# One kernel, three edits: the front of layer 0, the order of the first projections of layer 1, and the step from them into local attention

## What was changed

In the front of layer 0 the sums and the first normalization move into the last weight pass; the bf16 copy of a normalized pair is made by a casting DMA instead of ScalarE; ScalarE expands the block scales, so that the last product of a quantization reads plain bf16 rows; the projection of the scores writes four time blocks to 128 partitions and goes ahead of the last two FFN pairs; the chain behind it works on 128x512, with a small matmul (`low`) that carries the sums from block to block, and DMAs put the results back on 32 rows, for which the barrier doesn't wait. In layer 1 the order is queries, keys, values; the norm matmul trails by three halves instead of two; the bound, the buffers and the mask are set up among the value tiles; the barrier ahead of local attention is gone, and the memsets of ones are spread over its steps. Host arrays are repeated for 128 partitions; the work on `dv3`, `thd` and `wyb` moves unchanged behind the first weight pass.

```diff
-    def barrier(self, name="ph"):
+    def barrier(self, name="ph", but=()):
+        but = [t[0] for t in but]
         for s in ["te", "act", "dve", "gp"] + self.slots:
-            if self.cnt(s):
+            if self.cnt(s) and s not in but:
                 self.need("sync", (s, self.cnt(s)))
...
     mark = kb.marker()
     emit_l0_ffn(kb)
-    kb.barrier()
...
-    junk = [sb["sqd"], kb.S("junk", (128, D), BF16)]
+    junk = kb.S("junk", (128, D), BF16)
+    pwx = sb["sqd"][:].bitcast(BF16)
     dwf = kb.S("dwf", (128, 256), F32)
...
-    svec = kb.S("svec", (32, 8), F32)
-    srw = kb.S("srw", (128, 256), BF16)
+    svec = kb.S("svec", (128, 8), F32)
+    srw = kb.S("srw", (128, 8 * 224), BF16)
...
-            do("vector", lambda e: e.tensor_scalar(
+            t_w = do("vector", lambda e: e.tensor_scalar(
                 out=pwq[:], in0=amax, scalar1=0.25, scalar2=None, op0=ALU.mult))
+            need("scalar", t_w)
+            t_x = do("scalar", lambda e: e.activation(
+                pwx.rearrange("p (b k) -> p b k", k=32),
+                pwq[:].unsqueeze(2).broadcast_to([128, 64, 32]), AF.Identity,
+                bias=0.0, scale=1.0))
             t = do("vector", lambda e: e.tensor_scalar(
...
-        mul = (scl if wide else pwq[:]).unsqueeze(2).broadcast_to([128, 64, 32])
-        t = do("vector", lambda e: e.tensor_tensor(
-            out.rearrange("p (b k) -> p b k", k=32),
-            q1[:].rearrange("p (b k) -> p b k", k=32), mul, ALU.mult))
+        if wide:
+            t = do("vector", lambda e: e.tensor_tensor(
+                out.rearrange("p (b k) -> p b k", k=32),
+                q1[:].rearrange("p (b k) -> p b k", k=32),
+                scl.unsqueeze(2).broadcast_to([128, 64, 32]), ALU.mult))
+        else:
+            need("vector", t_x)
+            t = do("vector", lambda e: e.tensor_tensor(out, q1[:], pwx, ALU.mult))
         return t_free, t
...
-    t_junk = [None, None]
+    t_xnf, t_xns = [None, None], [None, None]
+    t_junk = [None]
...
         for j in range(2):
-            need("scalar", t_junk[0])
-            t_junk[0] = do("scalar", lambda e, _j=j: e.activation(
-                junk[0][:], xt[n % 3][:, _j * D:(_j + 1) * D], AF.Identity,
-                bias=0.0, scale=1.0, accum_out=L[:, _j:_j + 1]))
-            need("scalar", t_junk[1])
-            t = t_junk[1] = do("scalar", lambda e, _j=j: e.activation(
-                junk[1][:], xt[n % 3][:, _j * D:(_j + 1) * D], AF.Square,
-                bias=0.0, scale=1.0, accum_out=L[:, 2 + _j:3 + _j]))
+            for k, fn in enumerate((AF.Identity, AF.Square)):
+                need("scalar", t_junk[0])
+                t = t_junk[0] = do("scalar", lambda e, _j=j, _k=k, _f=fn: e.activation(
+                    junk[:], xt[n % 3][:, _j * D:(_j + 1) * D], _f, bias=0.0,
+                    scale=1.0, accum_out=L[:, 2 * _k + _j:2 * _k + _j + 1]))
         t_raw[p] = t
...
     def normalize(p):
         n, b, L = p + 4, p % 2, lst[:, p * 16:(p + 1) * 16]
-        need("scalar", t_stat[p], t_xnf[b])
+        need("scalar", t_stat[p], t_xnf[b], t_xns[b])
         for j in range(2):
             t_f = do("scalar", lambda e, _j=j: e.activation(
                 xnf[b][:, _j * D:(_j + 1) * D], xt[n % 3][:, _j * D:(_j + 1) * D],
                 AF.Identity, bias=L[:, 12 + _j:13 + _j],
                 scale=L[:, 10 + _j:11 + _j]))
-        need("scalar", *t_xnt[b])
-        for j in range(2):
-            t = do("scalar", lambda e, _j=j: e.activation(
-                xn_st[b][:, _j * D:(_j + 1) * D],
-                xt[n % 3][:, _j * D:(_j + 1) * D],
-                AF.Identity, bias=L[:, 12 + _j:13 + _j],
-                scale=L[:, 10 + _j:11 + _j]))
+        need("gpsimd", t_f, *t_xnt[b])
+        t = dma("gpsimd", f"s_xn{b}", lambda e: e.dma_start(
+            out=xn_st[b][:], in_=xnf[b][:]))
+        t_xns[b] = t
         if n + 3 < 4 + NP:
-            t_xt[n + 3] = load_pair(n + 3, t)
-        kb.t_xt_last = t
...
+    def first_norm():
+        shift(0)
+        normalize(0)
+        moments(1)
+    t_xq = [[None, None], [None, None]]
+    t_wq = []
+    need("vector", t_facw)
+    for n in range(4):
+        b = n % 2
+        need("vector", *t_xq[b])
+        if n == 3:
+            stats(0)
+            stats(1)
+        t_free, t_q = quant(xt[n % 3][:], xq_st[b][:], n,
+                            facw[:, n * 64:(n + 1) * 64], True, t_xt[n],
+                            (lambda: moments(0)) if n == 3 else None,
+                            first_norm if n == 3 else None)
+        if n == 3:
+            shift(1)
+        t_xt[n + 3] = load_pair(n + 3, t_free)
+        need("sync", t_q)
...
+        if n > 0:
+            continue
...
+    def project_time():
+        need("tensor", t_srw, *t_xnt[0], *t_xnt[1])
+        for k, (o, q0, w) in enumerate(((2048, 0, 512), (2560, -3, 3))):
+            for j in range(k, 4):
+                for dc in range(8):
+                    f = (lambda e, _o=o, _w=w, _d=dc, _j=j, _q=j * 512 + q0, _k=k:
+                         e.matmul(
+                             PS[:, _o:_o + _w],
+                             srw[:, _d * 224 + 96 - 32 * _j:_d * 224 + 224 - 32 * _j],
+                             xn_fm[:, _d * T + _q:_d * T + _q + _w],
+                             start=(_j == _k and _d == 0), stop=(_j == 3 and _d == 7)))
+                    t = do("tensor", f) if (j, dc) == (3, 7) else kb.op("tensor", f)
+        return t
...
             normalize(p + 1)
         quantize(p)
+        if p == NP - 1:
+            t_z = project_time()
         if p >= 1:
             ffn(p - 1)
...
+    WT = 512
+    sr_z = qa[:, 0:WT + 3]
+    sr_c = xnf[0][:, 0:WT]
+    negt = xt[0][:, 0:WT]
+    sr_d = xt[1][:, 0:WT]
+    pw_r, dh, dl = (sb["wgu0"][:, 2048 + k * WT:2048 + (k + 1) * WT] for k in range(3))
     need("sync", kb.t_xt_last)
     t_neg = dma("sync", "s_xt0", lambda e: e.dma_start(
         out=negt, in_=H["c_negtime"][:, :]))
-    need("scalar", small["l0_slopes"], small["l0_deriv"])
...
     need("vector", t)
-    do("vector", lambda e: e.tensor_copy(sb["pw_bf"][:], sr_c))
-    t = do("vector", lambda e: e.tensor_tensor_scan(
+    t_scan = do("vector", lambda e: e.tensor_tensor_scan(
         sr_d, sr_c, sr_c, 0.0, ALU.add, ALU.bypass))
+    t_w = do("vector", lambda e: e.tensor_copy(pw_r, sr_c))
+    need("tensor", t_scan, t_low)
+    t = do("tensor", lambda e: e.matmul(PS[:, 3072:3073], low, sr_d[:, WT - 1:WT],
+                                        start=True, stop=True))
+    need("vector", t)
+    t = do("vector", lambda e: e.tensor_copy(lst[:, 0:1], PS[:, 3072:3073]))
     need("vector", t)
     t = do("vector", lambda e: e.tensor_scalar(
-        out=sr_d, in0=sr_d, scalar1=1e-4, scalar2=None, op0=ALU.max))
...
+    t_d = do("vector", lambda e: e.tensor_tensor(dl, sr_d, dh, ALU.subtract))
+    def rows(name, dst, r0, src, after):
+        need("sync", after)
+        return [dma("sync", f"s_{name}{j}", lambda e, _j=j: e.dma_start(
+            out=dst[r0:r0 + 32, _j * WT:(_j + 1) * WT],
+            in_=src[_j * 32:(_j + 1) * 32, :])) for j in range(4)]
+    kb.t_pw = rows("pw", sb["pw_bf"], 0, pw_r, t_w)
+    kb.t_d2 = rows("dh", sb["d2"], 0, dh, t) + rows("dl", sb["d2"], 32, dl, t_d)
...
+        need("tensor", *kb.t_pw)
         for s in two:
...
-            need("tensor", t_mfree[0])
+            need("tensor", t_mfree[0], *kb.t_d2)
...
-    wv = RK[:, 0:8192]
...
-    need("gpsimd", t_down)
...
-        if len(late) == 2:
+        if len(late) == 3:
             late.pop(0)[1]()
         if late:
             late[-1][0]()
         late.append((turn, norm))
-    def settle_late():
-        if len(late) == 2:
-            late.pop(0)[1]()
-        for f in late.pop(0):
-            f()
...
-    settle_late()
+    for oc in range(8, 16):
+        project(oc, lambda o: X[:, o:o + 512], RK, 16, True)
+    def window_buffers():
+        kb.free_to(mark2)
+        for i in range(3):
+            kb.S(f"pw{i}", (128, 6 * 256), BF16)
+        for i in two:
+            kb.S(f"rw{i}", (128, 6), F32)
+        need("vector", st["rt"])
+        for i in range(3):
+            do("vector", lambda e, _i=i: e.memset(sb[f"pw{_i}"][:], 0.0))
+        need("sync", st["sqr"][0])
+        return dma("sync", "s_wmask", lambda e: e.dma_start(
+            out=sqr[0][:, 0:864], in_=H["c_wmask"][:, :]))
     t_one = do("vector", lambda e: e.memset(
         bass.AP(RV, 64, [[NT * 1040, 128], [65, NT * 16], [1, 1]]), 1.0))
     t_v = {}
+    t_b1 = None
     need("tensor", *t_wv, kb.t_bias1)
...
+        if i == 0:
+            late.pop(0)[1]()
+            late[-1][0]()
+        elif late:
+            late.pop(0)[1]()
+        elif t_b1 is None:
+            t_b1 = bound(0, sb["negb1"])
+            t_wm = window_buffers()
         eng = "scalar" if i % 2 else "vector"
...
-    need("vector", t_v[15], t_v[14])
-    st["z"] = [t_v[14], t_v[15]]
-    for oc in range(8, 16):
```

(209 more changed lines are left out.)

## The program it belongs to

```python
xn = layernorm(x)                       # layer 0
z = causal_conv4(xn @ W_in) + b_conv    # 2080 columns: 1024 values, 1024 gates, 32 scores
p = exp(clip(score_scale * z[..., 2048:], -20, 20))
p_w = p * time_w                        # decay and anchor weights, per head
den = cumsum(p_w)                       # over time
...                                     # cos/sin features, scans over time, y, gate, W_out
g = silu(mxfp4(xn) @ mxfp4(W).T + bias) # 4-bit blocks of 32, W is 1024 x 1024
x = x + s * g
xn = layernorm(x)                       # layer 1
q, k, v = split(xn @ Wqkv.T + bqkv)     # 16 heads of 64, rope on 16 of 64
A = softmax(q k / 8 over a window of 16) v
qa, ka = A @ Wqa.T + bqa, A @ Wka.T + bka
out = softmax(causal qa ka / 8) A @ Wd.T + bd
x = x + out * silu(moe_ffn(xn))         # 8 experts, top 1
```

## Where the time went without the edit

| | |
|---|---|
| measured, median of 3 (lowest to highest) | 2369.35 us (2278.07 to 2405.12) |
| profiled execution, its own time | 2277.88 us |
| its span, slowest core | 2276.4 us |
| granted clock of TensorE, mean | 0.857 to 0.860 on all cores |
| busy: TensorE, VectorE, ScalarE | 1619.9, 1362.1, 1247.6 us |
| 0 to 200 us: VectorE busy | 159.97 us |
| 1360 to 1420 us (queries): TensorE, VectorE busy, clock | 46.83, 36.85 us, 1.00 |
| 1515 to 1608 us (keys): TensorE, VectorE busy, clock | 71.06, 53.40 us, 0.99 |
| 1608 to 1640 us (into local attention): TensorE, VectorE busy | 5.15, 17.19 us |
| 1640 to 1722 us (local attention): TensorE, VectorE busy, clock | 68.86, 57.66 us, 0.50 |

### Profiler output for the unedited kernel

One profiled execution on the slowest core, in us unless ns is written; L12 is line 12 of the kernel. 1 busy time (PEld: TensorE's weight loads), 2 busy tenths in 40 slices (PEclk: granted clock), 3 DMA queues, 4 the chain that ended last, 5 costly groups with the idle time before them and its releaser, 6 DMA issues.

```text
span 2276.4 us, 23370 instructions; the slowest of 8 cores (2271.8 to 2276.4 us)
## 1 busy us (share of the span) xinstructions
PE 1619.9 (71%) x7314; PEld 649.8 (29%) x7445; DVE 1362.1 (60%) x1789; ACT 1247.6 (55%) x1441; POOL 173.9 (8%) x244
## 2 busy tenths in 40 slices
PE   0066456666765665669999997797387888886786
PEld 0022122222221221234444443233263323331222
DVE  8788589999988888654332016326574344342654
ACT  1474178889878887631111123123253777878783
POOL 1000032323100000000000000000031000000000
PEclk9988777777777777779999999899657999998998
DMA  7453221110131211364541021001021000002223
GB/s 167 106 115 57 41 37 27 16 28 14 28 65 37 53 42 33 91 162 75 93 74 28 1 47 24 5 10 24 9 55 32 13 10 15 15 5 47 75 93 121
DMA packets 103697, 113.25 MB, mean 50 GB/s; under 512 B 80148, under 2 KB 80564, under 8 KB 101496
## 3 DMA queue, kind: packets, MB, share of 16 engines
q1 hardware_dynamic: 91192, 71.05, 12.3%
q0 software_dynamic: 12384, 40.69, 11.0%
HBM read 115.96 MB, written 16.81 MB: 58 GB/s over the span
## 4 chain that ended last, share of the span: by engine, by line
PE 43%; DVE 22%; ACT 18%; issue 13%; DMA 1%; DVEq 0%; ACTq 0%; SPq 0%; POOL 0%; POOLq 0%
PE PS L1384 10%; PE PS L1437 5%; PE PS L1806 3%; PE PS L1938 3%; DVE cs L929 3%; PE PS L1900 3%; PE PS L1614 3%; PE PS L793 2%; PE PS L824 2%; PE PS L1036 2%; ACT pt L1913 2%; DVE rt L1530 2%; ACT wgu L1913 2%; PE PS L970 2%; ACT sqr L1541 1%
## 5 line engine op out<-in xcount | busy, mean ns | idle before, releaser
L1384 PE MATMUL PS<-xn_fm,wgu 128*128 128x512 bf16 x1003 | 221.6, 381 | 1.3 <-issue 0.2
L959 PE MATMUL PS<-sq,bones 128*128 128x512 bf16 x254 | 93.0, 504 | 122.5 <-ACT sq L942 122.3
L793 PE MATMUL PS<-xn_fm,wz 128*128 128x512 bf16 x499 | 127.0, 407 | 29.2 <-SPq L111 26.3
L929 DVE TENSOR_TENSOR_SCAN cs<-vr,carr 128x1024 bf16<-128x1024 bf16 x64 | 147.6, 2339 | 0.0
L929 DVE TENSOR_TENSOR_SCAN cs<-vr 128x1024 bf16<-128x1024 bf16 x64 | 143.7, 2279 | 0.0
L1913 ACT ACTIVATE wgu<-PS,negb 128x1024 bf16<-128x1024 f32 (+2 forms) x128 | 122.3, 985 | 38.9 <-PE PS L1900 38.8
L1394 ACT ACTIVATE rl<-PS 128x1024 bf16<-128x1024 f32 x32 | 32.7, 1023 | 199.5 <-PE PS L1384 199.5
L1913 ACT ACTIVATE pt<-PS,negb 128x1024 bf16<-128x1024 f32 (+2 forms) x128 | 121.3, 977 | 35.5 <-PE PS L1900 35.5
L1806 PE MATMUL PS<-RQ,wgu 128*128 128x512 bf16 x500 | 128.8, 401 | 9.4 <-DVE RV L1781 8.4
L1384 PEld LDWEIGHTS PS<-xn_fm,wgu 128*128 128x128 bf16 x1024 | 100.6, 98 | 122.0 <-issue 2.5
L942 ACT ACTIVATE sq<-cs 128x1024 bf16<-128x1024 bf16 x128 | 127.7, 1045 | 5.9 <-DVE cs L929 4.9
(11 more groups left out here) (304 smaller groups left out, 3209.3 us busy)
## 6 DMA issues: line engine op xcount, KB each, us to landing
wz<-l_wz POOLq DMA_DIRECT2D x32, 384.0 KB, 4.8
xt<-x SPq DMA_DIRECT2D x8, 1024.0 KB, 6.3
wgu<-l_wgu POOLq DMA_DIRECT2D x8, 1024.0 KB, 11.8
wgu<-l_wproj POOLq DMA_DIRECT2D x32, 256.0 KB, 3.6
RQ<-x SPq DMA_DIRECT2D x16, 512.0 KB, 4.7
out<-RQ SPq DMA_DIRECT2D x16, 512.0 KB, 3.1
xres<-x SPq DMA_DIRECT2D x10, 512.0 KB, 6.0
x<-sgt SPq DMA_DIRECT2D x10, 512.0 KB, 2.6
```

Of the source, the lines that this page charges most:

```text
L793: f = (lambda e, _s=s, _d=dc: e.matmul(P[:, _s * 512:(_s + 1) * 512], wz[:, _d * 128:(_d + 1) * 128], xn_fm[:, _d * T + h * W + _s * 512: ...
L929: t_vrfree[r] = t_scan[s] = do("vector", lambda e: e.tensor_tensor_scan(cs[r][k][:], vr[r][:], vr[r][:], init, ALU.add, ALU.bypass))
L959: t = do("tensor", lambda e, _s=s2, _r=r: e.matmul(PM[:, _s * 512:(_s + 1) * 512], bones[:], sq[_r][k][:, _s * 512:(_s + 1) * 512], start= ...
L1384: g = (lambda e, _w=w, _f=f, _d=dc, _b=bb, _t=tt: e.matmul(PS[:, _b + _f * 512:_b + (_f + 1) * 512], _w[:, _d * 512 + _f * 128:_d * 512 + ...
```

## Forecast, written ahead of the run

VectorE was taken to bound layer 0's front, TensorE and its waits layer 1's projections, and a serial tail the step into local attention. 48 + 44 + 30 - 4 = 118 us off 2278 gave 2160 us, 8 in 10 between 2122 and 2222.

## Measured

The edit saved 5.2% of the run time.

The changed kernel takes 2173.21 us, the median of three runs from 2171.46 to 2174.45 us. The ratio to the kernel before (2278.07 and 2304.56 us) is 0.9484, with a 95% interval from 0.9353 to 0.9615; by the two profiled executions alone (2171.46 and 2277.88 us) it is 0.953. The profiled execution took 2171.46 us, with a span of 2169.9 us on its slowest core (core 3), against 2276.4 us before.

A forecast was written before the change was run, and what follows sets the result against it.

The forecast's parts named there:

- The front of layer 0: Layer 0 up to the recurrent stage: earlier sums, plain bf16 last products and a shorter end save 48 us together.
- the step into local attention: Layer 1, last squares to first exponential: all but about 4 of 31 us moves under value tiles; 30 us with a pause.
- The norm matmul three halves behind: Layer 1 query and key projections: one more half of slack hides most of TensorE's waits for squares, saving 44 us.
- The ones in local attention: Memsets of ones cost local attention up to 7 us, partly repaid by a better starting clock; 4 us subtracted in the sum.
- The tail: Layer 0, last token pass to recurrent stage: 128 partitions and score matmuls under the last pass cut 62 to some 25 us.
- The first token pass: Layer 0, normalization wait about 13 us after the weight passes: earlier sums give 8 us back, less small work moved forward.
- The products: Layer 0, eight last products: plain bf16 takes each from 2.30 to near 1.2 us, up to 8 us; ScalarE may keep half.
- The strongest way to the other side: Casting DMA paces token passes (40 us), denser matmuls lower the projections' clock (80 us): 2280 us; no chance of its own given.

## Review

### Why the prediction was right, and where its terms were off

The forecast was 2160 us, 118 us less than the 2278 us of the profiled execution before; the kernel took 2171 to 2174 us, and the spans differ by 106.5 us. The main cause is layer 1: the stretch from the first query matmul to the first exponential of local attention went from 295.4 to 216.7 us, 78.7 of the 106.5. Put back one at a time, the old distance of the norm matmul made this stretch 43.5 us longer, and the old order with the serial step 40.5 us. The front of layer 0 gave 27.7 us, and local attention took 3.5 back. That the sum came within 12 us of the forecast is in part luck: the front fell 20 us short, and the step into local attention gave 5 to 10 us more than its term.

- **The norm matmul three halves behind: 44 us forecast, 38 to 43.5 seen.** TensorE takes its matmuls in the order written. Before, it stood 26.1 us in 16 query halves ahead of the norm matmul, because the squares of the half two behind were still on their way through VectorE and ScalarE. Some 17 us of this lay between the halves, with the matmuls of the next half still to come; the other 9 (4.71 and 4.33) are the two waits behind the last query half, where no further half could run, and the forecast counted that pause again in its next term. With one more half of distance the waits for squares are gone from the profile, and the spacing of the halves fell from 5.84 to 4.52 us. With the distance alone put back to two, the spacing was 5.84 us again and this stretch 43.5 us longer. With the old order and the serial step put back it was 40.5 us longer, which leaves 38.2 of the 78.7 us to the distance. The Trainium skill, "TensorE: Matmul & The Clock Gate", section "Architectural detail: the array is 16× 32×32, not 1× 128×128", says that TensorE's queue can pull weight loads ahead of matmuls under way, and names nothing else that it moves; the trace agrees, as no matmul of the next half ran in those 17 us.
- **The step into local attention: 30 us forecast, 35 to 40.5 seen.** The forecast counted the 31 us from the last squares to the first exponential less a remainder of 4, and a few for the pause between queries and values. The squares that it read as the last, at 1606.73 us, are those of the last half but one; the last start at 1613.04, 25.3 us ahead of the exponential. But TensorE had run out of projections before that: with only the old order and the serial step put back, 35.8 us lay between the last key matmuls and the first exponential, and this stretch grew by 40.5 us. With the distance alone put back it grew by 43.5, which leaves 35.2 of the 78.7 us to the order and the step. In the changed kernel the bound, the mask and the memsets run under the value tiles, which fill TensorE, the barrier is gone, and the first window exponential comes 1.9 us behind the last of these tiles.
- **The ones in local attention: 4 us forecast as a net loss, 3.5 seen.** Spread over the steps they cost 94.0 us for 90.6, and with them back ahead of the stage, together with the old order, it took 90.4 us. The better clock hoped for at its start is not there, as the last section shows.
- **The front of layer 0: 48 us forecast, 27.7 seen. This is the step that failed.** Three terms were in it.
  - *The tail, 35 to 38 forecast, 20.4 seen.* The forecast took the product that ends at 207.8 us for the end of the last token pass. It is the seventh's; the eighth ran from 207.74 to 222.88 and was hidden from the chain of waits, which followed TensorE there. So the tail before was 47.5 us (222.88 to 270.36), not 62. The tail after, 27 us, is what was forecast (some 25). With the chain put back on 32 partitions the recurrent stage started 7.7 us later, so the width is less than half of the 20.4. In that run the chain starts right behind the last pass and takes 35.1 us, nearly the 34.8 of before; before, 12.7 us passed between the two, with 8.77 us of score matmuls in them. So the other 12.7 us are the earlier place of the score matmuls and of the small work ahead of them, though no run put that back alone.
  - *The first token pass, 8 forecast as a gain, 2.5 lost.* It did start earlier, at 81.79 instead of 86.48, but then took 28.0 us instead of 20.8. The load of the third pair stood in SyncE's queue behind transposes that waited for the 10.35 us casting DMA, so the sums that VectorE needs in the middle of the pass came late. With that load issued first the pass took 14.8 us. Yet only 3.4 us of it reached the end of the stage, because two later passes then waited over 7 us each for ScalarE. The trace shows a loop through transposes, FFN, SiLU and the next normalization behind these waits; no run tried to break it.
  - *The products, up to 8 forecast, 7.4 to 9.8 seen.* Each went from 2.29 to 1.23 us, which is 7.4 us over the seven passes behind the first. These passes went from 115.6 to 105.8 us, and what gave the other 2.4 us was not traced. The Trainium skill, "VectorE: DVE Perf Modes", section "What auto-detection actually checks", gives a double rate to an operation whose tensors are all 16-bit with unit step; the trace agrees, 1226 ns with the scales written out as rows against 2292 ns with them broadcast.
- **The strongest way to the other side did not come.** The forecast of it was that the casting DMA paces every token pass and that denser matmuls lower the clock in the projections. The clock stayed at 1.00 from 1310 to 1455 us with TensorE busy 143.63 of 145 us, and the seven later passes got shorter. In the chain of waits of the front the casting DMA stands once, with 10.35 us in the first token pass; with the tail's chain put back on 32 partitions, which leaves the token passes as they are, it stood there a second time, with 8.97 us in a later pass, and the last pass still ended at the same time (215.4 us, there 215.6).

### What to carry to other kernels

Where an engine takes its work in the order written, put a step that needs a result of other engines as far behind its producer as the buffers allow; the waits of that engine show about what one more step of distance can bring. Here they were 26.1 us for the queries and 25.9 for the keys, of which 18 lay at the two ends, where no further half could run, and the step brought 38 to 43.5 us. Set up the next stage under the last matmuls that fill TensorE, and order the stages so that such a run of matmuls comes last. A wait in a queue that also issues loads can hold those loads too, and the end of a pass is to be read from its engine's own timeline, since the chain of waits leaves out what ran beside it.

### What the runs showed of the hardware that was not expected

The granted clock of the changed kernel falls at once when local attention starts, though long matmuls at the full clock come directly before it. Busy time by stretch (us; busy and count of TensorE, its weight loads, VectorE, ScalarE and GpSimd; granted clock; DMA share; GB/s):

```profile
1310.00:1455.00 145.00, 143.63 (x640) 57.04 (x637) 106.82 (x118) 62.98 (x61) 7.92 (x15) 1.00 0.20 28
1505.00:1530.00 25.00, 23.73 (x108) 9.09 (x107) 3.68 (x3) 3.08 (x3) 0.00 (x0) 1.00 0.00 0
1530.00:1534.00 4.00, 2.45 (x35) 2.00 (x33) 2.35 (x5) 2.48 (x4) 0.00 (x0) 0.73 0.01 4
1534.00:1538.00 4.00, 3.49 (x37) 2.73 (x36) 3.04 (x8) 2.23 (x3) 0.00 (x0) 0.50 0.00 0
```

The value tiles run at 1.00, the level of 2.4 GHz; with the short window matmuls the clock averages 0.73 from 1530 to 1534 us, and from 1534 us it is 0.50, the level of 1.2 GHz, as it was in this stage before. So the low clock of local attention does not need the pause that the change removed.

A casting DMA that turns one pair from f32 to bf16 within the on-chip memory took 10.35 us for the first pair and 6.6 us in the median of eight, where ScalarE needed two activations of 1.23 us.
